# Attention scores in seven single banks, quotients by block transposes on VectorE

## What was changed

Each score matmul now writes one bank of a ring of seven (banks 0 to 6) and waits by itself for that bank; PV sums in bank 7. ScalarE takes a tile's exps as one bank and three banks, or in three instructions where the three would run over the ring's end: 27 exps for each batch element instead of 24. An exp buffer holds a whole tile, three of them. The transposes of the sums and of the quotients are made by VectorE in blocks of 32 x 32, the division lies between them, and the output product takes one entry of the ring after tile 6. The value bias is multiplied by the output weights once, at the start, and added to the output bias. The order of the heads changes with it. Cut to what bears on this (comments on engines added):

```diff
+BANKS = 7
+ACC = 7
+T_OUT = 6
+NS = 4 * KT
+RING_LEN = NS + 1
+def entry(t, g):
+    return 4 * t + g + (t > T_OUT)
+OUT_ENTRY = entry(T_OUT, 3) + 1
+OUT_BANK = OUT_ENTRY % BANKS
+def exps_of(t):
+    first = entry(t, 0) % BANKS
+    if first in (0, 1, 2, 3, 6):
+        return (0, 1), (1, 4)
+    return ((0, 1), (1, 3), (3, 4)) if first == 4 else ((0, 1), (1, 2), (2, 4))
+EXPS = tuple((t, lo, hi) for t in range(KT) for lo, hi in exps_of(t))
+NX = len(EXPS)
+FREED_BY = {entry(t, g): k + 1 for k, (t, lo, hi) in enumerate(EXPS) for g in range(lo, hi)}
+EXPS_TO = {t: k + 1 for k, (t, _, _) in enumerate(EXPS)}
...
-        acc_s = view(carve(4 * T), 4 * T)
+        acc_s = view(carve(512), 512).rearrange("p (a q) -> p a q", a=4)
+        accT = view(carve(512), 512).rearrange("p (a q n) -> p a q n", a=4, n=32)
+        rden = view(carve(16), 16).rearrange("p (a q) -> p a q", a=4)
+        attn = view(carve(128), 128).rearrange("p (q a d) -> p q a d", q=4, a=4)
+        attnT = view(carve(128), 128)
...
-        pexp = [view(carve(UC), UC) for _ in range(NP)]
+        pexp = [view(carve(2 * UC), 2 * UC) for _ in range(NP // 2)]
...
             # TensorE
+            def score(u, t, g, bank):
+                m, lo = rows_of(t), 32 * g
+                return nc.tensor.matmul(ps[0:m, bank, 0:4 * T], kT[u][lo:lo + 32, t * 128:t * 128 + m],
+                                        qbd[u][lo:lo + 32, :, :], start=True, stop=True)
...
             def pv_tile(b, u, t):
                 if t == 0:
                     pe.wait_ge(v_in[u], 8 * (b - u) + 16)
+                pe.wait_ge(exp_done, NX * b + EXPS_TO[t])
+                if t == 0 and not (isinstance(b, int) and b == 0):
+                    pe.wait_ge(acc_copied, b)
...
                 for n in (2 * t, 2 * t + 1):
-                    pe.wait_ge(exp_done, NU * b + n + 1)
...
                     pv_unit(u, n).then_inc(pv_done, 1)
...
+            def post_out(b, bank):
+                pe.wait_ge(quotients_ready, b + 1)
+                cross_out(bank).then_inc(out_posted, 1)
+            def bank_free(b, e):
+                first = isinstance(b, int) and b == 0
+                if e >= BANKS:
+                    if e - BANKS == OUT_ENTRY:
+                        if not first:
+                            pe.wait_ge(out_taken, b)
+                    else:
+                        pe.wait_ge(exp_done, NX * b + FREED_BY[e - BANKS])
+                elif not first:
+                    pe.wait_ge(exp_done, NX * (b - 1) + FREED_BY[e - BANKS + RING_LEN])
...
                 for t in range(KT):
-                    for n in (2 * t, 2 * t + 1):
-                        if not (first and n < SS):
-                            pe.wait_ge(exp_done, NU * b + n - SS + 1)
+                    for g in range(4):
+                        bank_free(b, entry(t, g))
...
-                        scores(u, n).then_inc(scored, 1)
+                        score(u, t, g, entry(t, g) % BANKS).then_inc(scored, 1)
...
-                    for at, name in CHORES:
-                        if at == t and not first:
-                            take_chore(b - 1, name)
+                    if t == T_OUT and not first:
+                        bank_free(b, OUT_ENTRY)
+                        post_out(b - 1, OUT_BANK)
...
             # ScalarE
-                for n in range(NU):
-                    m = rows_of(n // 2)
-                    if not (first and n < NP):
-                        act.wait_ge(pv_done, NU * b + n - NP + 1)
-                    act.wait_ge(scored, NU * b + n + 1)
-                    nc.scalar.activation(pexp[n % NP][0:m, :].rearrange("p (a n) -> p a n", a=2),
-                                         ps[0:m, 2 * (n % SS):2 * (n % SS) + 2, 0:4 * T], ACT.Exp,
+                for t, lo, hi in EXPS:
+                    m, bank = rows_of(t), entry(t, lo) % BANKS
+                    if lo == 0 and not (first and t < 3):
+                        act.wait_ge(pv_done, NU * b + 2 * (t - 3) + 2)
+                    act.wait_ge(scored, NS * b + 4 * t + hi)
+                    nc.scalar.activation(pexp[t % 3][0:m, 4 * T * lo:4 * T * hi].rearrange("p (a n) -> p a n", a=hi - lo),
+                                         ps[0:m, bank:bank + hi - lo, 0:4 * T], ACT.Exp,
                                          scale=float(D) ** -0.5).then_inc(exp_done, 1)
...
             # VectorE
+            def copy_sums():
+                return V.tensor_copy(acc_s[:, :, 0:T], ps[:, ACC, 0:4 * T].rearrange("p (a q) -> p a q", a=4))
+            def quotients(link):
+                link(V.transpose(accT.rearrange("p a q n -> p (a q) n"), acc_s.rearrange("p a q -> p (a q)").rearrange(
+                    "p (k n) -> p k n", n=32)))
+                link(V.reciprocal(rden, accT[:, :, :, D]))
+                for e in range(2):
+                    src = accT.rearrange("p (u e) q n -> p u e q n", e=2)[:, :, e, :, VW * e:VW * e + D]
+                    den = rden.rearrange("p (u e) q -> p u e q", e=2)[:, :, e, :]
+                    dst = attn.rearrange("p q (u e) d -> p u e q d", e=2)[:, :, e, :, :]
+                    last = V.tensor_tensor(dst, src, den.unsqueeze(3).broadcast_to([128, 2, 4, D]), ALU.mult)
+                link(last)
+                return V.transpose(attnT.rearrange("p (q n) -> p q n", n=32), attn.rearrange("p q a d -> p q (a d)"))
...
                 if not first:
                     add_bias(b - 1, link)
-                    for _, name in CHORES:
-                        take_chore(b - 1, name, link)
+                    dve.wait_ge(acc_copied, b)
+                    quotients(link).then_inc(quotients_ready, 1)
+                    dve.wait_ge(out_posted, b)
+                    take_out(b - 1, OUT_BANK).then_inc(out_taken, 1)
```

More of the change, by code:

```diff
@@ L43 @@
 VW = D + 1
-ARENA = 42080
+ARENA = 42732
 UC = 8 * T
@@ L71 @@
 NBK = 6
-CHORES = ((5, "sums"), (7, "attn"), (9, "out"))
-NCH = len(CHORES)
-CHORE = {name: i for i, (_, name) in enumerate(CHORES)}
+BANKS = 7
[3 more added lines that the diff above has]
+RING_LEN = NS + 1
+assert RING_LEN % BANKS == 0
+def entry(t, g):
[11 more added lines that the diff above has]
+EXPS_TO = {t: k + 1 for k, (t, _, _) in enumerate(EXPS)}
 def rows_of(t):
@@ L101, in build @@
         wog = sb("wog", [C, C])
-        vecc = sb("vecc", [C, 9])
+        vecc = sb("vecc", [C, 10])
         bo2 = sb("bo2", [C, 1])
-        bias_s = sb("bias_s", [T, 2, C])
+        bias_s = sb("bias_s", [T, C])
         dec = sb("dec", [128, Q4])
@@ L167, in build @@
         qbd = [view(carve(Q4 * T), Q4 * T).rearrange("p (j t) -> p j t", j=Q4) for _ in range(2)]
-        acc_s = view(carve(4 * T), 4 * T)
-        rden = view(carve(H), H, rows=T)
-        attn = view(carve(C), C, rows=T).rearrange("p (h d) -> p h d", h=H)
-        attnT = view(carve(T), T)
+        acc_s = view(carve(512), 512).rearrange("p (a q) -> p a q", a=4)
[3 more added lines that the diff above has]
+        attnT = view(carve(128), 128)
         xTt = view(carve((T + 1) * B), (T + 1) * B)
@@ L204, in build @@
         assert at[0] <= over_wkv
-        pexp = [view(carve(UC), UC) for _ in range(NP)]
+        pexp = [view(carve(2 * UC), 2 * UC) for _ in range(NP // 2)]
+        bvb = xo[:, 3400:3400 + T]
         wexp = [view(carve(E * C), E * C).rearrange("p (e n) -> p e n", e=E) for _ in range(3)]
@@ L270, in build @@
         ctx_in = [sem(f"ctx_in{i}") for i in range(2)]
-        chore_posted = sem("chore_posted")
-        chore_taken = sem("chore_taken")
+        quotients_ready = sem("quotients_ready")
+        out_posted = sem("out_posted")
+        out_taken = sem("out_taken")
+        bv_spread = sem("bv_spread")
         amax_ready = sem("amax_ready")
@@ L288, in build @@
         g_pv = sem("g_pv")
+        g_quot = sem("g_quot")
         g_acc = sem("g_acc")
@@ L397, in next_k @@
             def next_k(b, u):
-                sp.wait_ge(scored, NU * (b + 1))
+                sp.wait_ge(scored, NS * (b + 1))
                 sp.wait_ge(kbound_ready, b + 1)
@@ L415, in _ @@
             with sp.If(redo):
-                sp.wait_ge(chore_taken, NCH * B)
+                sp.wait_ge(out_taken, B)
                 with sp.Fori(0, B) as b:
-                    sp.wait_ge(g_taken, NCH * b + 1)
+                    sp.wait_ge(g_taken, b + 1)
                     passed(sp)
@@ L469, in _ @@
             nc.tensor.matmul(ps[:, 7, 0:1], wo_s[:], vecc[:, 7:8], start=True, stop=True).then_inc(gnb_posted, 1)
+            pe.wait_ge(bv_spread, 1)
+            nc.tensor.matmul(ps[0:T, 7, 128:128 + C], bvb, wxo_s[:], start=True, stop=True).then_inc(gnb_posted, 1)
             pe.wait_ge(evacuated, NUN)
@@ L518, in _, with cross_out @@
             q_projection(NG - 1, 1)
[L520 to L534, removed]
+            def cross_out(bank):
+                return nc.tensor.matmul(ps[0:T, bank, 0:C], attnT[:, 0:T], wxo_s[:], start=True, stop=True)
+            def score(u, t, g, bank):
```

(94 more changed lines are left out.)

## The program it belongs to

```python
def cross_attention(query, key, value, Wq, bq, Wk, bk, Wv, bv, Wo, bo):
    B, Sq, H = query.shape                       # 32, 100, 128
    Sk = key.shape[1]                            # 1444
    q = (query @ Wq + bq).reshape(B, Sq, N_HEADS, HEAD).transpose(0, 2, 1, 3)   # 16 heads of 8
    k = (key @ Wk + bk).reshape(B, Sk, N_HEADS, HEAD).transpose(0, 2, 1, 3)
    v = (value @ Wv + bv).reshape(B, Sk, N_HEADS, HEAD).transpose(0, 2, 1, 3)
    scores = jnp.einsum('bhqd,bhkd->bhqk', q, k) / np.sqrt(HEAD).astype(np.float32)
    attn = jax.nn.softmax(scores, axis=-1)
    out = jnp.einsum('bhqk,bhkd->bhqd', attn, v)
    return out.transpose(0, 2, 1, 3).reshape(B, Sq, H) @ Wo + bo

x = layernorm(x + recurrent_attention(x))        # a scan over 100 steps, 16 heads
x = layernorm(x + cross_attention(x, ctx_1024, ctx_1024))
x = layernorm(x + experts(x))                    # 8 experts, the top two weighted
```

## Where the time went without the edit

| what | value |
|---|---|
| time, median of 3 runs | 1268.12 us (1267.08 to 1269.27) |
| the profiled execution | 1267.64 us, span 1265.8 us |
| busy TensorE matmul | 1170.4 us, 92% of the span |
| busy ScalarE | 865.5 us, 68% |
| busy VectorE | 575.3 us, 45% |
| exps of the scores (line 853) | 768 instructions, 600.6 us, 834 ns each |
| score matmuls (line 541) | 3072, 546 ns each, overlapping |
| PV matmuls (line 549) | 6144, 336 ns each, overlapping |
| chain that ended last | TensorE 83%, of it line 541 30% and line 549 24% |

### Profiler output for the unedited kernel

The page is one execution under the profiler, slowest core; times in us unless marked ns, Lnnn a source line. Parts: engine busy times, 40 slices in busy tenths (PEclk is TensorE's granted clock), DMA queues, the critical chain, the costliest instruction groups (busy, mean ns, idle before and its releaser), DMA issues.

```text
span 1265.8 us, 31106 instructions
## 1 busy us (share of the span) xinstructions
PE 1170.4 (92%) x11669; PEld 617.7 (49%) x11669; DVE 575.3 (45%) x1826; ACT 865.5 (68%) x1258; POOL 85.3 (7%) x131
## 2 busy tenths in 40 slices
PE   8659888886799999999999999999999999699997
PEld 3336555554634444444444444444444444477775
DVE  6999978785712121121211212122121210588886
ACT  4435555552378888888888888888888888365654
POOL 1124433330000000000000000000000000000000
PEclk9769999997989999999999999999999999799999
DMA  3039999994022121221312212122121220000000
GB/s 125 1 150 361 362 364 375 353 365 166 1 75 81 52 103 51 75 79 51 103 51 77 77 54 100 51 80 74 56 98 51 82 72 0 4 7 13 6 13 14
DMA packets 33031, 135.26 MB, mean 107 GB/s; under 512 B 4464, under 2 KB 11612, under 8 KB 32988
## 3 DMA queue, kind: packets, MB, share of 16 engines
q1 hardware_dynamic: 32988, 134.76, 30.1%
HBM read 81.14 MB, written 53.61 MB: 106 GB/s over the span
## 4 chain that ended last, share of the span: by engine, by line
PE 83%; DVE 7%; DMA 7%; ACT 1%; issue 1%; SPq 0%; DVEq 0%; ACTq 0%
PE ps L541 30%; PE ps L549 24%; DMA arena<-ctxT_dram 7%; PE ps L685 4%; PE ps L443 4%; PE ps L449 4%; PE ps L673 4%; PE ps L678 4%; PE ps L525 1%; PE ps L534 1%; DVE arena L984 1%; PE ps L458 1%; PE ps L494 1%; PE ps L459 1%; PE ps L666 1%
## 5 line engine op out<-in xcount | busy, mean ns | idle before, releaser
L853 ACT ACTIVATE arena<-ps 128x800 f32<-128x800 f32 (+1 forms) x768 | 600.6, 834 | 125.4 <-PE ps L541 109.7
L541 PE MATMUL ps<-arena 32*128 32x400 f32 (+1 forms) x3072 | 404.2, 546 | 4.2 <-DVE arena L1254 4.2
L549 PE MATMUL ps<-arena 128*18 128x200 f32 x6144 | 336.4, 336 | 0.0
L549 PEld LDWEIGHTS ps<-arena 128*18 128x18 f32 x6144 | 142.2, 97 | 262.5 <-ACT arena L853 167.3
L541 PEld LDWEIGHTS ps<-arena 32*128 32x128 f32 (+1 forms) x3072 | 150.7, 177 | 119.2 <-issue 85.1
L443 PE MATMUL ps<-wv_s,arena 128*128 128x128 f32 (+1 forms) x768 | 102.7, 289 | 41.3 <-DMA arena<-ctxT_dram 18.4
L443 PEld LDWEIGHTS ps<-wv_s,arena 128*128 128x128 f32 (+1 forms) x768 | 90.2, 193 | 68.6 <-ACT arena L773 43.0
L1285 DVE COPY arena<-ps 128x400 f32<-128x400 f32 x32 | 18.4, 574 | 229.1 <-PE ps L549 229.1
L766 ACT ACTIVATE arena<-ps 128x512 f32<-128x512 f32 (+1 forms) x96 | 48.5, 565 | 76.4 <-DMA v_d<-arena 74.9
L449 PE MATMUL ps<-arena,wk_s 128*128 128x482 f32 (+1 forms) x192 | 87.8, 594 | 0.0
L940 POOL TENSOR_TENSOR arena<-arena 128x256 f32<-128x256 f32 x100 | 72.9, 729 | 173.2 <-DVE arena L1122 172.5
(11 more groups left out here) (155 smaller groups left out, 939.2 us busy)
## 6 DMA issues: line engine op xcount, KB each, us to landing
v_d<-arena SPq DMA_DIRECT2D x32, 864.0 KB, 8.9
arena<-v_d SPq DMA_DIRECT2D x32, 864.0 KB, 4.5
arena<-ctxT_dram SPq DMA_DIRECT2D x34, 722.0 KB, 6.8
k_d<-arena SPq DMA_DIRECT2D x32, 722.0 KB, 9.4
arena<-k_d SPq DMA_DIRECT2D x32, 722.0 KB, 4.1
out_dram<-arena SPq DMA_DIRECT2D x8, 200.0 KB
arena<-w_dram SPq DMA_DIRECT2D x3, 512.0 KB
arena<-xT_dram SPq DMA_DIRECT2D x2, 512.0 KB, 4.3
```

Of the source, the lines that this page charges most:

```text
L541: last = nc.tensor.matmul(ps[0:m, 2 * slot + i, 0:4 * T], kT[u][lo:lo + 32, t * 128:t * 128 + m], qbd[u][lo:lo + 32, :, :], start=True, st ...
L549: last = nc.tensor.matmul(ps[32 * j:32 * j + 2 * VW, 6, un * 200:un * 200 + 200], vst[u][0:m, t, c:c + 2 * VW], pexp[n % NP][0:m, j * 200: ...
L853: nc.scalar.activation(pexp[n % NP][0:m, :].rearrange("p (a n) -> p a n", a=2), ps[0:m, 2 * (n % SS):2 * (n % SS) + 2, 0:4 * T], ACT.Exp, ...
```

## Timing with the edit

Change in run time: -3.6%.

The changed kernel takes 1223.18 us (median of four runs, 1223.12 to 1223.89), the kernel before 1268.69 us in the same session: a ratio of 0.9643, 95% interval 0.9626 to 0.9659, or 45.5 us less. The profiled execution has a span of 1221.3 us, 44.5 less than before.

The account below looks back on a forecast made before the run. TensorE was to keep setting the attention stage's pace; 31 x (0.81 for transposes + 1.0 for the ended wait) = 56 us at most, less 7 to 15 given back, leaves about 46: 1222 us, 1203 to 1245 in 8 of 10 cases.

Parts of the forecast that it names:

- The loop: Attention stage: TensorE and ScalarE wait for one another inside score groups; ending it saves 12 x 0.085 = 1.0 us a batch element.
- The transposes: Attention stage: moving the sums' and quotients' transposes from TensorE to VectorE saves 0.57 + 0.24 = 0.81 us a batch element.
- the give-back: Attention tiles: four score waits instead of two, and three-exp tiles' leftover waits, return 0.02 to 0.04 us a tile, 7 to 15.
- the statement on the last score: Ring of seven banks: a tile's last score waits for the previous tile's one-bank exp, the other three for exps two tiles back.
- the transposes' term of 25 us: Attention stage: transposes taken off TensorE, 0.81 us for each of 31 batch elements.
- the ring's term of 31 us: Attention stage: the wait in the score groups goes wholly, 1.0 us for each of 31 batch elements.
- ScalarE did not take over: Attention stage: ScalarE needs 18.8 us plus three instructions, under 20.0 a batch element; TensorE, at 20.7, still sets the pace.
- The way to slower: Score matmuls: a wait ahead of each stops row groups overlapping; 0.25 us more per tile gives 1336 us; slower had chance 0.04.

## Looking back

### Why the prediction was right in its sum, and where its steps missed

The main cause of the 45.5 us: two things, of about the same size. The transposes left TensorE, which sets the pace of the attention stage, and the ring with a one-bank exp first ended a loop in which TensorE and ScalarE waited for one another. With the transposes moved and the old pairs of banks kept, the kernel took 1248.7 us against 1266.6 (ratio 0.9851, by which it is 19 us); the ring on top of that brings the ratio to 0.9643, another 26 us. By the stage alone the two parts are 21.6 and 25.3 us.

- **The loop was read rightly.** The prediction took 0.89 us as the plain length of a tile's score group and what two neighbouring groups had beyond it, 0.085 us each on average, as a wait for the exp of the tile before, although TensorE shows no gap. The records of the kernel before show the wait itself: in the score group at 704.05 us the second pair's weights are loaded 0.19 us after the first pair's, and 0.05 us after the exp that frees their slot has ended; after the change the four are loaded within 0.02 us (group at 722.50). Nearly all groups then take 0.88 us; with the pairs kept, 0.89 and 1.08 alternate. A busy share of 92% hid this, since the wait lay between overlapping matmuls. In the chain it was worth 21.34 - 20.19 = 1.15 us a batch element (the twelve tiles before and after, without the long group told below), where 1.0 was said.
- **What opens the loop is the order of the exps, not the finer waits alone.** With single-bank waits kept but exps of two and two banks in seven of twelve tiles, groups of 1.08 us came back and the kernel took 1237.2 us, 29 us more than with one tile so split. What the finer waits are worth by themselves was not measured. A tile's fourth score needs the bank of the first score of the tile before; with one bank first, that is free after an exp of 0.50 us instead of 0.83.
- **The transposes were put too high.** 31 x 0.81 = 25 us was forecast, the move alone gave 19 us (interval 16 to 22). A batch element fell by 0.73 us rather than 0.81, because with the pairs kept its twelve tiles took 21.42 us instead of 21.34. And outside the stage 2.7 us were lost (the stage fell by 21.6 us, the span by 18.9). What made either longer is not shown. VectorE had the time for the work: its quotients were ready 3.3 us before TensorE asked for them.
- **The failed step: where the give-back sits.** The prediction had the last score of every tile wait for a one-bank exp, and laid 7 to 15 us of give-back on four waits a tile and on the tiles with three exps. Neither cost shows: apart from the group behind the output product, and the first of every second batch element (0.96 to 1.04), the groups take 0.89 us at most. But the statement on the last score is false for one tile. The output product takes an entry of the ring, so the fourth score of the tile behind it needs a bank of the three-bank exp before it, which ends at 725.04 while the score could have gone at about 724.6. That is 1.37 - 0.88 = 0.49 us once a batch element, 31 x 0.49 = 15 us. With tile 6's exps taken as two and two banks the wait goes, and the kernel takes 1208.5 us (ratio 0.9533). By these runs the transposes' term of 25 us was 6 too high; the ring's term of 31 us was 9 too low, as the ring with that wait taken away is worth 40 (ratio 0.9533 against 0.9851); and the give-back was 14 to 15 us, the upper end of what was allowed, from another cause. That the forecast of 1222 met 1223.2 so closely is luck: the misses cancel.
- **ScalarE did not take over.** Its exps were bounded at under 20.0 us a batch element, 18.8 and three added instructions at 0.4 (which is 20.0, not under it). They measured 610.1 / 32 = 19.1 us: 96 added instructions cost 9.5 us, 0.10 each, as an exp begins before the one ahead has ended (at 723.87 against 723.47 + 0.50). ScalarE was busy for 90% of the stage after the change (700 to 900 us) against 83% before.
- **The way to slower did not happen.** A wait ahead of each score matmul leaves their overlap as it was: four scores in 0.88 us, each record about 0.5 us long.

### What to carry to other kernels

An engine without a gap in the chain can still be waiting inside a group of overlapping matmuls: compare the shortest and the longest of equal groups, and look for idle time of the partner engine at the same pace. In a ring, write down for each entry which instruction frees it; anything inserted into the ring shifts that for the entries behind, and one of them may land on the longest release. Before moving work off the pacing engine, see whether there is such a wait that could take it up: here the same transposes cost nothing when put where TensorE had to wait.

### What the runs showed of the hardware

The exps by size in the attention stage of the changed kernel (ScalarE by form, 700 to 900 us; line, operation, shapes, count | busy us, mean ns):

```profile
L876 ACT ACTIVATE arena<-ps 128x1200 f32<-128x1200 f32 x77 | 89.8, 1166 | 0.0
L876 ACT ACTIVATE arena<-ps 128x400 f32<-128x400 f32 x132 | 64.6, 504 | 19.3 <-PE ps L557 11.2
L876 ACT ACTIVATE arena<-ps 128x800 f32<-128x800 f32 x28 | 23.5, 839 | 0.0
```

The slope is (1166 - 504) / 800 = 0.83 ns a column, which leaves 504 - 400 x 0.83 = 0.17 us for an instruction. The Trainium skill, in "ScalarE: Activation LUTs", section "Rules for kernel authors", tells one to budget about 0.83 ns an element and some 0.3 us for each instruction with its bias from a pointer; the slope agrees, and these exps without such a bias show the smaller share.

A one-bank exp does not begin earlier than a two-bank one did: it starts 0.97 us after its tile's first weight load (722.50 to 723.47 in the timeline of the changed kernel), where the two-bank exp before started 0.99 us after it (715.43 to 716.42). Behind the output product too, where ScalarE had been idle for 0.52 us, it is 0.97 us (724.58 to 725.55). The four score matmuls overlap: by their records, whose ends are modelled, those loaded at 722.50 end between 723.43 and 723.45. The gain of the small exp is that it ends earlier.

Small matmuls posted one by one cost more than in a row: the four transposes, the transpose of the quotients and the output product took 0.57 + 0.24 + 0.39 = 1.20 us as three pieces between other work, and 0.58 + 0.09 + 0.22 = 0.89 us one after the other.
